# Routing weights of twenty hidden chunks brought by DMA from a DRAM scratch instead of by TensorE products

### Which function is being tuned?

```python
x = layernorm(x + attention(x, Wq, Wk, Wv, Wo))            # x: (4, 1024, 256)
probs = softmax(x @ gate_weight.T)                          # 32 experts
top, index = top_k(probs, 8)
weights = top / sum(top)
# the last four of the eight may be moved to the most similar of the first four
combine = sum(one_hot(rerouted, 32) * weights[..., None], axis=1)   # (tokens, 32)
for e in range(32):
    g, u = split(x @ gate_up[e].T, 2)                       # 96 columns each
    y += (silu(g) * u) @ down[e].T * combine[:, e:e + 1]
x = layernorm(x + y)
```

### What does the change do?

The four first chunks keep their TensorE products. One further product, made once right after that of chunk 0, sums the three parts of the weights into 32 rows of float32; ScalarE copies them out of PSUM to `cw_rows`, and SyncE's queue stores them (64 KB) to a DRAM scratch. For chunks 4 to 23 the queue reads the row of an expert from there and writes it to each partition that belongs to this expert: two transfers to a chunk, 256 KB in all, into a ring of four SBUF tiles `cwd`. VectorE multiplies `bb` by the tile instead of by the PSUM bank. The same queue still fetches the experts' weights, now in the order of the plan.

```diff
+SPREAD = 4
+NCW = 4
...
             plan.append(("weigh", i - LAG))
+        if i == LAG:
+            plan.append(("rows_out",))
...
+            cw_rows = sbl("cw_rows", [E, NTOK])
+            cwd = [sbl(f"cwd{r}", [P, NTOK]) for r in range(NCW)]
...
-                for k in range(len(EARLY_PIECES), len(PIECES)):
-                    cut_done(sp, k - NSTAGE)
-                    fetch(sp, k)
+
+                def spread_rows(k):
+
+                    if k >= SPREAD + NCW:
+                        sp.wait_ge(h_done, k - NCW + 1)
+                    row, stop = k * P, (k + 1) * P
+                    while row < stop:
+                        e = row // FF
+                        end = min((e + 1) * FF, stop)
+                        sp.dma_start(cwd[k % NCW][row - k * P:end - k * P],
+                                     weights_d[e:e + 1].to_broadcast([end - row, NTOK])).then_inc(cwd_loaded[k % NCW], 16)
+                        row = end
+
+                for k in range(len(EARLY_PIECES) - NSTAGE, len(EARLY_PIECES)):
+                    cut_done(sp, k)
+                    fetch(sp, k + NSTAGE)
+                for kind, *step in PLAN:
+                    if kind == "cut" and step[1] != "ACT" and len(EARLY_PIECES) <= step[0] < len(PIECES) - NSTAGE:
+                        cut_done(sp, step[0])
+                        fetch(sp, step[0] + NSTAGE)
+                    elif kind == "rows_out":
+                        sp.wait_ge(rows_copied, 1)
+                        sp.dma_start(weights_d, cw_rows[:]).then_inc(rows_stored, 16)
+                        sp.wait_ge(rows_stored, 16)
+                        for k in range(SPREAD, SPREAD + NCW):
+                            spread_rows(k)
+                    elif kind == "weigh" and SPREAD <= step[0] < CHUNKS - NCW:
+                        spread_rows(step[0] + NCW)
...
+                def rows_out():
+
+                    pe.wait_ge(cwT_ready, 1)
+                    nc.tensor.matmul(misc[0:E], sel[:].rearrange("p (e f) -> p e f", f=FF)[:, :, 0], cwT[:],
+                                     start=True, stop=True).then_inc(rows_summed, 1)
+
                 def weigh(k):
...
+                    if k == 1:
+                        pe.wait_ge(rows_copied, 1)
...
-                    elif kind == "weigh":
+                    elif kind == "rows_out":
+                        rows_out()
+                    elif kind == "weigh" and step[0] < SPREAD:
                         weigh(*step)
...
+                    elif kind == "rows_out":
+                        act.wait_ge(rows_summed, 1)
+                        nc.scalar.copy(cw_rows[:], misc[0:E]).then_inc(rows_copied, 1)
...
                 def weigh(k):
-                    dve.wait_ge(cwb_done, k + 1)
+                    if k < SPREAD:
+                        dve.wait_ge(cwb_done, k + 1)
+                    else:
+                        dve.wait_ge(cwd_loaded[k % NCW], 2 * 16 * ((k - SPREAD) // NCW + 1))
                     dve.wait_ge(bb_done, JOB_OF[k] + 1)
                     if k >= NHF:
                         low_done(dve, k - NHF)
-                    nc.vector.tensor_tensor(hf[k % NHF][:], bb[k % NB][:], cwb[k % 2][:], ALU.mult).then_inc(h_done, 1)
+                    nc.vector.tensor_tensor(hf[k % NHF][:], bb[k % NB][:], (cwb[k % 2] if k < SPREAD else cwd[k % NCW])[:],
+                                            ALU.mult).then_inc(h_done, 1)
```

More of the change, by code:

```diff
@@ L273, in block_program @@
 def block_program(nc, xT, xo, pack_d, Wo, gateT, guT, dT, sim, ident_d, iota_d, rankw_d, krow_d, qrow_d,
-                  signs_d, sel_d, out_d):
+                  signs_d, sel_d, weights_d, out_d):
     with ExitStack() as ctx:
@@ L397, in block_program @@
         r2_ready, stats2_ready, mv2_ready, veps2_ready, rstd2_ready, ob_ready, out_stored = sem("r2_ready"), sem("stats2_ready"), sem("mv2_ready"), sem("veps2_ready"), sem("rstd2_ready"), sem("ob_ready"), sem("out_stored")
+        rows_summed, rows_copied, rows_stored = sem("rows_summed"), sem("rows_copied"), sem("rows_stored")
+        cwd_loaded = [sem(f"cwd_loaded{r}") for r in range(NCW)]
         chain = sem("chain")
@@ L1296, in build_program @@
     out = nc.dram_tensor("out", (NTOK, D), F32, kind="ExternalOutput").ap()
-    block_program(nc, *args, out)
+    weights = nc.dram_tensor("weights", (E, NTOK), F32, kind="Internal").ap()
+    block_program(nc, *args, weights, out)
     return nc
```

### What did one profiled run look like?

How to read it: one execution, slowest core, us unless ns; L and a number is a source line. 1 busy time by engine, 2 the same in 40 slices (tenths; PEclk the granted TensorE clock), 3 DMA queues, 4 the chain that set the end, 5 groups by cost and what they waited for, 6 DMA issues and landing times.

```text
span 229.1 us, 5912 instructions; the slowest of 8 cores (224.1 to 229.1 us)
## 1 busy us (share of the span) xinstructions
PE 210.5 (92%) x1728; PEld 157.4 (69%) x1728; DVE 150.0 (65%) x310; ACT 102.9 (45%) x199; POOL 94.7 (41%) x152
## 2 busy tenths in 40 slices
PE   6896999899999989999999998899999999999980
PEld 4664645465554535668989976668778888999970
DVE  0066898978987787221465962998655456887855
ACT  2162034856873847776233554233333224655310
POOL 0375222567758671100000578938042422456302
PEclk9998799999997999999999999999999999999998
DMA  5599604832223306420000063042200002010002
GB/s 91 159 132 145 74 2 143 244 110 64 84 74 99 111 4 103 120 93 3 3 3 0 3 153 123 14 128 69 70 3 0 1 0 65 16 64 0 0 3 93
DMA packets 8550, 15.26 MB, mean 67 GB/s; under 512 B 2253, under 2 KB 5453, under 8 KB 8520
## 3 DMA queue, kind: packets, MB, share of 16 engines
q1 hardware_dynamic: 6376, 8.44, 15.1%
q0 software_dynamic: 2000, 6.05, 12.0%
q10 hardware_dynamic: 144, 0.38, 0.6%
HBM read 13.53 MB, written 0.52 MB: 61 GB/s over the span
## 4 chain that ended last, share of the span: by engine, by line
PE 72%; DMA 10%; DVE 6%; issue 5%; POOL 4%; SPq 1%; POOLq 0%; DVEq 0%; ACT 0%; ACTq 0%
PE ring L662 21%; PE scored L662 17%; PE ring L543 9%; PE pv L592 7%; PE scored L568 6%; DMA xt<-in_xT 3%; DMA qs<-qp 3%; DMA rankw<-in_rankw 2%; POOL prod L1172 2%; PE ring L547 2%; PE misc L631 1%; PE misc L693 1%; PE pv L693 1%; PE misc L518 1%; DMA qs<-mrow 1%
## 5 line engine op out<-in xcount | busy, mean ns | idle before, releaser
L662 PE MATMUL scored<-xr,wg 128*128 128x512 f32 (+1 forms) x264 | 52.7, 348 | 2.4 <-DVE ga L1031 2.4
L887 DVE TENSOR_REDUCE mx<-ring 128x1 f32<-128x512 f32 (+1 forms) x80 | 51.0, 680 | 5.9 <-PE ring L547 3.9
L768 ACT ACTIVATE pr<-scored 128x512 f32<-128x512 f32 x72 | 39.2, 605 | 27.1 <-PE scored L570 13.4
L662 PEld LDWEIGHTS scored<-xr,wg 128*128 128x128 f32 x264 | 41.1, 188 | 9.7 <-issue 4.2
L1156 POOL TENSOR_TENSOR wg<-stage,wg 128x256 fp32r<-128x256 f32 x48 | 34.8, 755 | 16.5 <-ACT wg L822 16.5
L662 PE MATMUL ring<-wd,hr 128*128 128x256 f32 x288 | 39.5, 295 | 0.0
L662 PEld LDWEIGHTS ring<-wd,hr 128*128 128x128 f32 x288 | 37.3, 190 | 0.8 <-issue 0.2
L543 PE MATMUL ring<-ks,qs 104*128 104x512 bf16 (+1 forms) x96 | 31.7, 360 | 4.7 <-issue 1.6
L814 ACT CAST hr<-hf 128x512 fp32r<-128x512 f32 x24 | 14.9, 620 | 30.8 <-DVE hf L1045 23.5
L808 ACT ACTIVATE th<-scored 128x512 f32<-128x512 f32 (+1 forms) x29 | 14.6, 503 | 28.1 <-PE scored L662 22.8
L1031 DVE SCALAR_TENSOR_TENSOR ga<-th,scored 128x512 f32<-128x512 f32 (+1 forms) x29 | 16.3, 561 | 14.4 <-ACT th L808 14.2
(11 more groups left out here) (168 smaller groups left out, 242.7 us busy)
## 6 DMA issues: line engine op xcount, KB each, us to landing
stage<-in_guT POOLq DMA_DIRECT2D x8, 384.0 KB, 3.8
stage<-in_guT SPq DMA_DIRECT2D x8, 384.0 KB, 3.5
stage<-in_dT SPq DMA_DIRECT2D x5, 384.0 KB, 3.1
stage<-in_dT POOLq DMA_DIRECT2D x3, 384.0 KB, 3.8
xt<-in_xT SPq DMA_DIRECT2D x2, 512.0 KB, 7.9
qs<-qp SPq DMA_DIRECT2D x12, 64.0 KB, 6.9
qs<-qp POOLq DMA_DIRECT2D x12, 64.0 KB, 7.1
sel<-in_sel POOLq DMA_DIRECT2D x1, 576.0 KB, 5.7
```

What stands on the lines that cost most here:

```text
L662: last = nc.tensor.matmul(dst, lhs(a, c), rhs(b, c), start=(first and i == 0), stop=(stop and i == len(pairs) - 1))
L768: nc.scalar.activation(pr[x % NPR][:], scored[x % RB][:], ACT.Exp, scale=SCALE).then_inc(exp_done, 1)
L887: nc.vector.tensor_reduce(dst, bank[:, 0:len(unit) * keys].rearrange("p (n k) -> p n k", k=keys), AX.X, ALU.max).then_inc(ring_free, 1)
```

### How fast was the old version?

| what | value |
|---|---|
| time, median of 3 runs | 230.53 us (230.22 to 231.28) |
| the profiled execution's own time | 230.79 us |
| its span, slowest core (core 4) | 229.1 us |
| spans of all cores | 224.1 to 229.1 us |
| busy: TensorE / its weight loads | 210.5 us (92%) / 157.4 us (69%) |
| busy: VectorE, ScalarE, GpSimd | 150.0, 102.9, 94.7 us |
| DMA over the span | 15.26 MB, 67 GB/s |

### What did the forecast say?

The prediction took TensorE to set the pace: twenty products left out save 4.6 us, one added costs 0.23 us, 4.4 us net, less 0.4 us for VectorE waits, 4.0 us. It gave 226.5 us, range 225.3 to 229.6.

### Faster or slower?

The kernel now needs 0.59% more time.

| | before | changed |
|---|---|---|
| time, median of 21 runs each | 230.09 us | 231.72 us |
| ratio to the kernel before | 1 | 1.0059 (95% interval 1.0038 to 1.0079) |
| spans of the cores in the profiled execution | 224.1 to 229.1 us | 224.9 to 229.7 us |
| DMA over the span | 15.26 MB, 67 GB/s | 20.55 MB, 89 GB/s |

The changed kernel is slower by 0.6%, about 1.4 us; 226.5 us was predicted. One of the 21 runs of each kernel (247.33 and 243.15 us) was in a slow state of the chip that comes with either kernel, and the ratio leaves such runs out, so it is not quite that of the two medians. The profile after is of core 1, its slowest; that of before was of core 4.

The account below looks back on a forecast made before the run.

Parts of the forecast that it names:

- TensorE sets the pace, and twenty products of 0.23 us are on the chain: Last stage: TensorE alternates `down` 1.43 us and weigh product 0.23 us; removing twenty products saves 4.6 us, 4.4 us net.
- the 4.0 us forecast: Whole kernel: predicted saving, 4.4 us net from TensorE's products less 0.4 us for waits for VectorE.
- The wait ahead of chunk 7: At chunk 7's `down`, TensorE would come some 1.5 us earlier and wait for VectorE; within the 0.4 us taken off.
- the sum: The prediction's arithmetic: 4.4 us net saving, less 0.4 us for VectorE waits; 5.0 us available per transfer with four tiles.
- The spreads should be in time: Ring of four tiles: a transfer has 5.0 us, while a larger fetch of 384 KB landed in 3.1 us.
- VectorE "nearly" takes over: VectorE's pair per chunk: 1.2 us alone, about 1.8 us beside GpSimd, against TensorE's 1.43 us; rings even that out.
- the term that was put at 0.4 us: Taken off the 4.4 us saving for the wait at chunk 7's `down` and other waits for VectorE.
- The strongest way to a slower kernel: Ring of tiles: spreads land after 6.9 us, 1.9 us per chunk, giving 234.3 us; slower by over 0.5%: 0.12.

### Why was the prediction wrong?

The main cause: TensorE's saving was real, but two other limits lay just behind its pace, and each of them alone was enough to eat it. Tiles of routing weights, which the change spreads by DMA from a DRAM scratch, came late; and VectorE, which multiplies by them, became slower than TensorE had been. Four kernels show it, three of which leave the routing weights of later chunks out of the result. With both limits taken away (only four chunks spread, and the multiplication `hf` reading a PSUM bank as before) the ratio to the kernel before, run beside it, was 0.9863 (0.9812 to 0.9914). With only the slow multiplication left (four chunks spread) it was 1.0001 (0.9964 to 1.0037), with only the late transfers left (all chunks spread, `hf` from PSUM) 1.0036 (0.9994 to 1.0079), and with both, as in the change, 1.0059 (1.0038 to 1.0079). The losses, 1.4% and 1.7%, do not add up: together they are 2.0%. That a chunk which waits for one of them hides the other is the likely reason, but no run shows it.

- **TensorE sets the pace, and twenty products of 0.23 us are on the chain: right for the kernel before.** With both new costs gone, TensorE ran the last 17 chunks without a gap at 1.43 us each, the 0.23 us of the product gone from each. The kernel was 3.1 us faster than before, 2.0 to 4.3 us by its interval, which takes in the 4.0 us forecast. That the chain never left TensorE in the last stage was not quite so: it did once, for 0.37 us, behind the weight cut that VectorE does first.
- **The wait ahead of chunk 7: right in kind, too small in size.** The weight cut of VectorE made TensorE wait 1.32 us there in the changed kernel, and 1.31 us in the kernel without the two costs, where it is the only wait left. The 0.37 us of before went with the product that had waited, so the wait costs about 0.95 us, more than twice the 0.4 us that the sum had for this and all other waits for VectorE.
- **"The spreads should be in time": the first step that failed.** The sum had 5.0 us for a transfer, from a tile becoming free to its landing, and a landing time of 3.1 us, and it left out what stands in front of the transfer. SyncE's queue works in order, and between two spreads it has a fetch of expert weights that waits for a weight cut. In the changed kernel SyncE issued nothing from 194.8 to 197.9 us, until GpSimd's cut was done. The spread of chunk 14, whose tile had been free since 194.8 us, followed at 198.4 us, and its transfer took 4.64 us, with the fetch of 384 KB issued just ahead of it: 8.6 us from free tile to landing, and VectorE stood idle 2.86 us. The landing time itself was sized well, a median of 3.1 us on the slowest core. The Trainium skill's page "DMA: Bandwidth & Descriptors", section "Anatomy of one DMA — SWDGE (gpsimd) path", says that a semaphore wait is made by the issuing sequencer before dispatch and not by the DMA engines; the gap of 3.1 us in SyncE's issues agrees. To hold the last two fetches back by three chunks did not mend the time (1.007): the waits for a tile shrank to 0.6 us on one core, yet TensorE stood idle 3.5 us there, and 2.9 us of waits for tiles remained on the slowest.
- **VectorE "nearly" takes over, evened out by the rings of tiles and worth 0.4 us with the waits: the second step that failed.** The mechanism was named, but almost nothing was charged for it. The prediction took 1.2 us for a chunk alone and about 1.8 us beside GpSimd. In the kernel before, GpSimd cuts for 3.05 us out of every 5.0 us in the last stage, so an estimate of the mean from these figures is 1.6 us, already above TensorE's 1.43 us. A ring of three or four tiles evens out a short delay; it can't help against a pace. `hf` had kept its 0.69 us beside GpSimd while one input lay in PSUM; with both in SBUF it took 1.22 us there, as did the subtraction for the low part, for which 0.98 us had been read before. Three of the six instructions of three chunks are hit: 6 x 0.60 + 3 x 0.54 = 5.2 us, 1.74 us to a chunk, which is above the 1.66 us of before too. With only four chunks spread, so that no tile is late, TensorE took 28.1 us for its last 17 chunks, against 24.4 us with `hf` from PSUM as well: the term that was put at 0.4 us measured 3.7 us, besides the wait ahead of chunk 7. With GpSimd's last cuts shortened to 8 of 256 columns, `hf` fell to 684 ns and the ratio to 0.9884 (0.9824 to 0.9945), with both inputs still in SBUF. The Trainium skill's page "SBUF — State Buffer", section "SBUF: two separate sides", says that a VectorE instruction with two SBUF inputs and a GpSimd instruction that reads SBUF need the same port pair, which one of them holds for its whole instruction. The trace agrees in kind: 0.68 us alone, 1.22 us beside GpSimd, and 0.69 us beside it with an input in PSUM.
- **The strongest way to a slower kernel, spreads that land after 6.9 us: not what happened.** Landings in the changed kernel were 2.0 to 5.0 us on the slowest core. The lateness lay mostly in the queue, ahead of the issue.
- **The granted clock**, which the prediction left out, fell to 0.77 of the 2.4 GHz level in the mean of 206 to 212 us on the slowest core of the changed kernel, after TensorE had waited 2.06 us, and 42 matmuls ran in place of 49. The seven other cores kept 1.00 there, and lost 4.2 to 5.3 us to waits all the same; one of them took 36.8 us for the last stage, as long as the slowest core.

What stays open is how much of the loss a queue without these waits would save in a kernel that still makes all its transfers. With both the two fetches held back and `hf` from PSUM, the two lowest of four executions took 228.49 and 228.86 us, but gave no interval.

### What carries over to other kernels?

When work leaves the engine that sets the pace, work out the pace of the next one with its new operands: here VectorE stood at 1.2 us to a chunk alone and at 1.74 us beside GpSimd, and a tile moved from PSUM to SBUF made the difference, as with the tile in PSUM it kept up with TensorE's 1.43 us. Read a transfer's time from the moment at which its tile becomes free, with all that stands before it in the issuing queue and the semaphores these wait for, and not from issue to landing. If taking away one suspected cost changes nothing, take both away before either is given up: two limits at nearly the same height look innocent one at a time.

### What was not expected of the hardware?

A VectorE multiplication of 128 x 512 float32 took 1.22 us beside a GpSimd subtraction when both its inputs lay in SBUF, and 0.68 us beside it when one lay in PSUM. GpSimd pays as well: three passes of its cut took 2.16 us while VectorE stood idle and 3.04 us beside such VectorE instructions. Which of the two pays more depends on VectorE's mix: with `hf` from PSUM, no late tiles and GpSimd cutting most of the time, VectorE's subtraction, both inputs in SBUF, kept its 0.68 to 0.69 us in all but one case (1.27 us) from 198 to 212 us on the slowest core, and GpSimd's three passes took up to 3.16 us. With the passes shortened to 8 columns VectorE's mean was back at 0.68 us, though the trace still has GpSimd busy for 0.51 us in each.
